# A mixture of experts on one core: rows moved by indirect DMA, experts in falling order, all low halves of the weights made by VectorE

## The chip, the cores and the metric

The kernel runs on one core of a Trainium2 chip. The metric is device time in microseconds (us), the median of several runs. Engines are named as in the profile: PE (TensorE's matrix multiplications; PEld its weight loads), DVE (VectorE), ACT (ScalarE), POOL (GpSimd), and SP (SyncE), which here only issues DMAs.

## The reference

One layer on x of 512 tokens by 512 channels, in float32: a cross-attention over 8192 context rows, a causal self-attention, and a mixture of eight experts, each added to x after a layer norm. This is the part of the reference that the change touches, a little shortened:

```
logits = einsum('bsd,de->bse', x, gate_w) + gate_b
scores = softmax(logits)
topk_s, topk_i = top_k(scores, 2)
dispatch = einsum('bske,bsk->bse', one_hot(topk_i), topk_s)
xf, wf = x.reshape(512, 512), dispatch.reshape(512, 8)
out = zeros_like(xf)
for i in range(8):
    wi = wf[:, i:i + 1]
    h = relu(xf * wi @ w1[i] + b1[i])
    y = h @ w2[i] + b2[i]
    out = where(wi > 0, y, out)
```

A later expert overwrites an earlier one, so each token keeps the result of one expert only: the higher index of its two. w1[i] is 512 x 2048 and w2[i] 2048 x 512. The layer's result is x + out.

## The kernel before

The program is a chain of blocks; all engines finish a block before the next one begins. In order: the cross-attention (about 825 us), `test_and_output` (lines 774 to 866, its output projection, during which SP loads the weights of the self-attention), `self_attention` (from line 918), the routing block of `feed_forward` (lines 1318 to 1453), its experts block (1492 to 1727), and a block in which SP stores the result (1799 to 1803).

**Routing.** SP issues seven small loads (1322 to 1328). DVE normalises x into `xn`, PE turns it and makes the logits in 32 small matmuls (1342) once all seven loads are in. A chain of some fifty small DVE instructions, each waiting for the one before (`then`), picks for each token its expert and weight, counts the tokens of each expert and lays the tokens out in tiles of 128 slots, each tile of one expert. Line 1438 writes `table`: the expert of every tile, and the number of tiles (8 in the profiled run: the 68 weight splits of line 1722 are 4 + 8 x 8). Only then does SP know the first expert and issue the loads of its weights (1333): eight chunks of 1 MB, four of w1 (512 columns each) and four of w2 (512 rows each). DVE meanwhile scales `xn` by the weights (1441), and ACT, POOL and DVE split it into a high half `xs_h` and a low half `xs_l`, so that three fast matmuls (high by high, high by low, low by high) give a product of nearly float32 accuracy.

**One tile of the experts.** Weights are split likewise: ACT makes the high half of a chunk (`wsplit_h`, line 1722) and DVE (1647) or POOL (1524) the low half, `wsplit_l` = raw minus high. POOL makes it for chunks 1, 3 and 7 (`POOL_LOW`), DVE for the other five. There are eight raw buffers and four buffers of each half. A raw buffer is loaded anew by SP (1503) when its low half has been made. The work of a tile, in the order in which each engine issues it:

- PE: for w1 chunk i = 1 to 3 a product of 12 matmuls (1571), and after each the four turns of the chunk before (`turn_h`, 1599); then the four w2 products of 12 matmuls each, with the gather (1555) and turning (1563) of the next tile's rows among them; the next tile's product for w1 chunk 0; and the scatter (1639). Gather and scatter are eight matmuls each with a 0/1 matrix (`perm`, `permT`), two for each of the four row groups of x.
- DVE: makes `permT` (1687) and the next `perm` (1653), then for i = 0 to 3 the low half of a w2 chunk and the split of the turned hidden values into `hT_h` (1681) and `hT_l` (1683); low halves of the next tile; the split of the next rows (1659, 1661); y = product + b2 (1702), its split (1704, 1706), and four additions of the scattered y to x (1709).
- ACT: copies each product out of PSUM (1746), makes eight high halves, applies relu and bias in four small pieces for each chunk (1738).
- POOL: three low halves, and the loads of b1 and b2 for the next tile (1542, 1546).

The order is written out by hand; engines wait on counting semaphores. At the end x lies in SBUF and SP stores it in one DMA.

Of the kernel before, what the change touches and what calls it, by code (L numbers as in the profile page):

```python
# [12 lines left out]
P = 128  # L13
# [7 lines left out]
EPS = 1e-5  # L21

# [749 lines left out]
def test_and_output(s, d, oacc, dacc, x_out, bad):  # L772
# [4 lines left out]
    with ExitStack() as ctx:  # L777
# [14 lines left out]
        wo_in, xb_in = sem("wo_in"), sem("xb_in")  # L792
        den_made, rec_done, div_done, o_ready, low_done, mid_done, min_done, sum_made, y_made, out_sum = \
            [sem(n) for n in ("den_made", "rec_done", "div_done", "o_ready_t", "low_done", "mid_done",
                              "min_done", "sum_made", "y_made_t", "out_sum_t")]
        with nc.Block() as block:

            @block.sync
            def _(sp):
# [30 lines left out]
            def _(pool):  # L830
# [3 lines left out]
                for t in range(NT):  # L834
                    pool.tensor_tensor(x[:, t, :], x[:, t, :], bo[:, :], ALU.add).then_inc(out_sum, 1)

# [421 lines left out]
def feed_forward(s, d, x, x_out):  # L1258

    nc, ps = s.nc, s.ps  # L1260
    E, HID = 8, 2048
    HC = HID // 512
    TILES = T // P + E
    with ExitStack() as ctx:
# [6 lines left out]
        xn = sb("xn3", [P, NT, C])  # L1271
        xh, xl = sb("xs_h", [P, NT, C], F32R), sb("xs_l", [P, NT, C], F32R)
        pos = sb("pos", [P, NT])
        slot = sb("slot", [P, 1])
        table = sb("table", [1, TILES + 1], I32)
        iota = sb("iota", [P, P])
        w1 = [sb(f"w1_{i}", [P, NC, 512]) for i in range(HC)]
        w2 = [sb(f"w2_{i}", [P, 4, C]) for i in range(HC)]
        b1, b2 = sb("b1", [P, HID // P]), sb("b2", [P, C])
        loaded, table_done = sem("r_loaded"), sem("table_done")  # L1280
# [3 lines left out]
        w1_d = d["w1"].rearrange("e (k p) h -> e p k h", p=P)  # L1284
        w2_d = d["w2"].rearrange("e (j p) n -> e p j n", p=P)

        def chunk(e, i):

            if i < HC:
                return w1_d[bass.ds(e, 1), :, :, i * 512:i * 512 + 512].squeeze(0)  # L1290
            return w2_d[bass.ds(e, 1), :, 4 * (i - HC):4 * (i - HC) + 4, :].squeeze(0)


        with ExitStack() as rc:
            def rb(name, shape, dt=F32):
                return rc.enter_context(nc.sbuf_tensor(name, shape, dt))

            xnT = rb("xnT3", [P, NC, T])
            gw, gb = rb("gate_w", [P, NC, E]), rb("gate_b", [P, E])
# [10 lines left out]
            step, lg_made, shifted, exped, rank_made, oh_ready, scaled, xh_done = \  # L1310
                [rc.enter_context(nc.semaphore(n)) for n in ("r_step", "lg_made", "shifted", "exped", "rank_made",
                                                             "oh_ready", "xw_scaled", "xh_done")]
# [5 lines left out]
            with nc.Block() as block:  # L1318

                @block.sync  # L1320
                def _(sp):
                    sp.dma_start(gw[:, :, :], d["gate_w"].rearrange("(k p) e -> p k e", p=P)).then_inc(loaded, 16)
                    sp.dma_start(gb[:, :], d["gate_b"].partition_broadcast(P)).then_inc(loaded, 16)
                    sp.dma_start(tri[:, :], d["tri"]).then_inc(loaded, 16)
                    sp.dma_start(iota[:, :], d["iota"].partition_broadcast(P)).then_inc(loaded, 16)
                    sp.dma_start(slot[:, :], d["slots"]).then_inc(loaded, 16)
# [3 lines left out]
                    sp.wait_ge(table_done, 1)  # L1330
                    e = sp.value_load(table[0:1, 0:1], min_val=0, max_val=E - 1)
                    for i in range(WC):
                        sp.dma_start(raw[i][:, :, :], chunk(e, i)).then_inc(w_in[i], 16)

                @block.tensor
                def _(pe):
                    s.ln.tensor_turn(pe, 2, xn)
                    pe.wait_ge(loaded, 112)
                    s.ln.wait_kept(pe, 1)
                    for t in range(NT):  # L1340
                        for k in range(NC):
# [8 lines left out]
                              stop=True).then_inc(rank_made, 1)  # L1350

                @block.scalar
                def _(act):
                    s.ln.scalar_roots(act, 2)
                    s.ln.scalar_keep(act, 2, xnT)
                    act.wait_ge(shifted, 1)
                    act.activation(ex[:, :, :], tmp[:, :, :], ACT.Exp).then_inc(exped, 1)
                    for t in range(NT):

                        act.wait_ge(scaled, t + 1)  # L1360
                        act.copy(xh[:, t, :], xn[:, t, :]).then_inc(xh_done, 1)

                @block.gpsimd
                def _(pool):
                    for t in range(2):
                        pool.wait_ge(xh_done, t + 1)
# [472 lines left out]
```

## Time and profile before

| | us |
|---|---|
| median of 3 runs (1340.37 to 1344.44) | 1342.46 |
| the profiled execution, its own time | 1332.43 |
| its span in the profile | 1330.8 |
| routing block begins | 998.7 |
| experts block begins | 1035.5 |
| first product of the first tile begins | 1044.5 |
| store of the result is issued | 1326.1 |

Over the whole span PE is busy for 88%, DVE 83%, ACT 64%, POOL 23%. The busy time of PE is modelled from pipelined matmuls, so it overstates how full PE is. In a row of the timeline or of the groups, the name left of the arrow is what is written, the name on the right what is read; "[8.07 <-PEq L1318]" is idle time ahead of an instruction and what ended it.

### The profile page before, as it was taken

The page shows a single profiled execution, that of the slowest core. Times are in us where ns is not written, and L with a number is a line of the kernel's source. Part 1 is how long each engine was busy: PE and PEld are TensorE (multiplying, and loading weights), DVE is VectorE, ACT ScalarE, POOL GpSimd, SP SyncE. Part 2 cuts the span into 40 slices and gives each one's busy share as a digit, 9 for nine tenths or more (in the row PEclk, how much of TensorE's full clock was granted, in tenths as well). Part 3 has the DMA queues.
Part 4 walks back from the last instruction along what each step waited for, and adds up shares of the span by engine and source line. Part 5 has one row for each costly group of instructions (what it writes and reads, how often), then busy time and mean ns, then how long its engine had stood idle before and what let it go on. Part 6 is the DMA issues. An engine that isn't in the chain of part 4 may idle for free. (4 is left out here: it accounts for less than half of the span.)

```text
span 1330.8 us, 17811 instructions
## 1 busy us (share of the span) xinstructions
PE 1174.5 (88%) x6018; PEld 734.2 (55%) x6018; DVE 1109.1 (83%) x1027; ACT 852.2 (64%) x1126; POOL 308.2 (23%) x153
## 2 busy tenths in 40 slices
PE   5699999999999999999999997486772698888885
PEld 3455555555555555555555542275532576666664
DVE  4488988898988898988889888946955789999997
ACT  3277777777777777777777775215721666666663
POOL 2010010010010011001001001425710534444444
PEclk9899999999999999999999999787886899999999
DMA  7844344434434334434433331448002967767671
GB/s 223 207 102 119 79 104 119 99 97 108 115 95 112 101 87 118 116 77 107 118 96 95 87 95 39 168 80 174 1 0 89 353 244 264 261 246 262 245 244 47
DMA packets 96198, 179.35 MB, mean 135 GB/s; under 512 B 12112, under 2 KB 12640, under 8 KB 96160
## 3 DMA queue, kind: packets, MB, share of 16 engines
q1 hardware_dynamic: 94192, 173.29, 45.3%
q0 software_dynamic: 1968, 5.58, 1.8%
q8 instruction: 21, 0.34, 0.1%
q14 instruction: 17, 0.14, 0.0%
HBM read 97.04 MB, written 2.10 MB: 74 GB/s over the span
## 5 line engine op out<-in xcount | busy, mean ns | idle before, releaser
L519 DVE TENSOR_TENSOR den_acc<-den_acc,probs 128x2048 f32<-128x2048 f32 x192 | 456.1, 2376 | 94.5 <-ACT probs L398 87.8
L398 ACT ACTIVATE probs<-psum 128x1024 f32<-128x1024 f32 x384 | 382.5, 1027 | 189.4 <-PE psum L300 177.8
L300 PE MATMUL psum<-wide,k_stack 128*128 128x512 f32 x1024 | 337.3, 412 | 17.8 <-DMA wide<-qh 10.7
L300 PEld LDWEIGHTS psum<-wide,k_stack 128*128 128x128 f32 x1024 | 172.5, 189 | 177.1 <-issue 105.6
L169 POOL TENSOR_TENSOR ctx_l<-ctx_raw,ctx_h 128x512 fp32r<-128x512 f32 x48 | 80.7, 1684 | 628.6 <-ACT ctx_h L402 628.6
L337 PE MATMUL psum<-probs,v 128*32 128x512 f32 x1536 | 191.1, 600 | 0.0
L1722 ACT CAST wsplit_h<-w 128x2048 fp32r<-128x2048 f32 x68 | 129.2, 1917 | 58.1 <-PE psum L1571 58.0
L1524 POOL TENSOR_TENSOR wsplit_l<-w,wsplit_h 128x2048 fp32r<-128x2048 f32 x26 | 133.2, 5124 | 140.2 <-ACT wsplit_h L1722 140.1
L519 DVE TENSOR_TENSOR den_acc<-den_acc,x 128x2048 f32<-128x2048 f32 x64 | 153.0, 2390 | 0.1
L398 ACT ACTIVATE x<-psum 128x1024 f32<-128x1024 f32 x128 | 126.5, 1025 | 0.0
L1647 DVE TENSOR_TENSOR wsplit_l<-w,wsplit_h 128x2048 fp32r<-128x2048 f32 x42 | 102.6, 2443 | 0.5 <-ACT wsplit_h L1722 0.4
L283 PE MATMUL psum<-wv_h,ctx_h 128*128 128x512 f32 x192 | 76.1, 396 | 12.7 <-DVE wv_l L479 11.9
L337 PEld LDWEIGHTS psum<-probs,v 128*32 128x32 f32 x1536 | 36.9, 108 | 85.2 <-issue 84.9
L1681 DVE CAST hT_h<-hf 128x512 fp32r<-128x512 f32 x32 | 79.7, 2491 | 0.0
L1571 PE MATMUL psum<-wsplit_h,hT_h 128*128 128x512 f32 x128 | 55.0, 430 | 27.1 <-DVE hT_l L1683 26.6
L283 PE MATMUL psum<-wv_h,ctx_l 128*128 128x512 f32 x192 | 75.9, 396 | 0.0
L286 PE MATMUL psum<-ctx_h,wk_h 128*128 128x512 f32 x192 | 75.8, 395 | 0.0
L283 PE MATMUL psum<-wv_l,ctx_h 128*128 128x512 f32 x192 | 75.6, 394 | 0.0
L286 PE MATMUL psum<-ctx_l,wk_h 128*128 128x512 f32 x192 | 75.5, 393 | 0.0
L286 PE MATMUL psum<-ctx_h,wk_l 128*128 128x512 f32 x192 | 75.2, 392 | 0.0
L337 PE MATMUL psum<-x,v 128*32 128x512 f32 x512 | 66.6, 592 | 0.0
L1571 PE MATMUL psum<-wsplit_h,xg_h 128*128 128x512 f32 x132 | 54.6, 413 | 7.6 <-DVE xg_l L1661 3.7
(215 smaller groups left out, 1713.5 us busy)
## 6 DMA issues: line engine op xcount, KB each, us to landing
w<-in_w SPq DMA_DIRECT2D x68, 1024.0 KB, 7.1
k_stack<-k_split SPq DMA_DIRECT2D x512, 128.0 KB, 2.7
ctx_raw<-in_ctxT SPq DMA_DIRECT2D x16, 768.0 KB, 4.6
b<-in_b POOLq DMA_DIRECT2D x9, 256.0 KB, 3.4
wide<-qh SPq DMA_DIRECT2D x8, 256.0 KB, 7.0
q_stack_s<-qh_s SPq DMA_DIRECT2D x8, 256.0 KB, 5.3
q_stack_s<-ql_s SPq DMA_DIRECT2D x8, 256.0 KB, 5.7
k_stack_s<-khl_s POOLq DMA_DIRECT2D x8, 256.0 KB, 11.1
```

The costliest lines, as they stand in the source:

```text
L169: pool.tensor_tensor(cl[par][:, k, :], craw[:, k, :], ch[par][:, k, :].bitcast(F32), ALU.subtract).then_inc(cl_done, 1)
L283: last = pe.matmul(bank(ps, 6), c[:, k, cols], w[:, k, :], start=(m == 0), stop=(m == 8))
L286: last = pe.matmul(bank(ps, 7), w[:, k, cols], c[:, k, :], start=(m == 0), stop=(m == 8))
L300: last = pe.matmul(sbank(j), ks[:, g, j, c * P:c * P + P], qs[:, j, g, :], start=True, stop=True)
L337: last = pe.matmul(ps[D * j:D * j + D, (4 + g % 2) * 512:(5 + g % 2) * 512], vb[par][:, c, hd:hd + D], pr[i % RING][:, j, :], start=(c == ...
L398: act.activation(pr[i % RING][:, 2 * pair:2 * pair + 2, :], ps[:, pair * 1024:pair * 1024 + 1024], ACT.Exp).then_inc((ea_done, eb_done)[pa ...
L519: dve.tensor_tensor(dacc[:, g, :, :], dacc[:, g, :, :], pr[i % RING][:, :, :], ALU.add).then_inc(den_added, 1)
L1524: pool.tensor_tensor(wl[i % WS][:, :, :], raw[i][:, :, :], wh[i % WS][:, :, :].bitcast(F32), ALU.subtract).then_inc(wl_pool, 1)
L1571: mm = pe.matmul(out, x[a][:, xcols, :], w[b], start=(first and m == 0), stop=(last and m == 2))
L1647: dve.tensor_tensor(wl[i % WS][:, :, :], raw[i][:, :, :], wh[i % WS][:, :, :].bitcast(F32), ALU.subtract).then_inc(wl_dve, 1)
L1681: dve.tensor_copy(hT[0][:, part, :], hf[i % 2][:, :, :]).then_inc(hh_kept, 1)
L1722: act.copy(wh[i % WS][:, :, :], raw[i][:, :, :]).then_inc(wh_done, 1)
```

## The change

1. **Tiles.** Experts are laid out from the highest to the lowest. Expert 7 always has at least one tile (a `memset` of 1), so the first expert is known without the table. SP issues its four w1 chunks first of all in the routing block, ahead of the small loads, and the four w2 chunks later; their first high and low halves are made within the routing block. All chunks come from one array `w12`, in which a chunk is contiguous (8 KB a partition, where a run was 2 KB).
2. **Rows.** In the routing block SP stores x and xn to HBM. DVE and PE make a table of slots: the token of each slot, where to write it, and its weight. In the experts block POOL fetches the 128 rows of xn for a tile, and the 128 rows of x that the result is added to, and writes the 128 result rows to `out`, each by one indirect DMA of 256 KB. ACT scales the fetched rows by their weights. The matmuls of gather and scatter, perm, permT, the additions to x, the splits of xn and y, and the block that stores the result are gone.
3. **Low halves.** DVE makes all eight of a tile, POOL none.
4. **Biases.** They are split into halves in `test_and_output` and stored to HBM; POOL fetches two rows of b1 and b2 a tile, and PE adds them by one matmul ahead of each product (five a tile). The relu then is one ACT instruction for a chunk straight into `hT_h`, and `hT_l` one DVE instruction from PSUM.

The diff, cut to its core:

```diff
@@ test_and_output
+                for b, name, n in zip(braw, ("b1", "b2"), wide_b):
+                    sp.dma_start(b[:, :], d[name].rearrange("e (q c) -> (e q) c", c=n)).then_inc(bias_in, 16)
+                sp.wait_ge(bias_low, 2)
+                for half, part in enumerate((bh, bl)):
+                    for b, b_d, n in zip(part, (s.b1_d, s.b2_d), wide_b):
+                        sp.dma_start(b_d[half].rearrange("e (q c) -> (e q) c", c=n), b[:, :].bitcast(F32))\
+                          .then_inc(s.bias_out, 16)
+                sp.wait_ge(s.bias_out, 64)
...
+                for i in range(2):
+                    pool.wait_ge(bias_high, i + 1)
+                    pool.tensor_tensor(bl[i][:, :], braw[i][:, :], bh[i][:, :].bitcast(F32), ALU.subtract)\
...
+                act.wait_ge(bias_in, 32)
+                for i in range(2):
+                    act.copy(bh[i][:, :], braw[i][:, :]).then_inc(bias_high, 1)
@@ feed_forward, routing block
+                    for i in range(HC):
+                        sp.dma_start(raw[i][:, :, :], d["w12"][E - 1, i, :, :, :]).then_inc(w_in[i], 16)
                     sp.dma_start(gw[:, :, :], d["gate_w"].rearrange("(k p) e -> p k e", p=P)).then_inc(loaded, 16)
...
+                    sp.dma_start(x_d.rearrange("(t p) c -> p t c", p=P), x[:, :, :]).then_inc(rows_out, 16)
                     sp.dma_start(iota8[:, :], d["iota"][0:E].partition_broadcast(P)).then_inc(loaded, 16)
                     sp.dma_start(iotaT[:, :], d["iota"][0:TILES].partition_broadcast(P)).then_inc(loaded, 16)
-                    sp.wait_ge(table_done, 1)
-                    e = sp.value_load(table[0:1, 0:1], min_val=0, max_val=E - 1)
-                    for i in range(WC):
-                        sp.dma_start(raw[i][:, :, :], chunk(e, i)).then_inc(w_in[i], 16)
+                    sp.wait_ge(s.ln.xn_done, 3 * NT)
+                    sp.dma_start(xn_d.rearrange("(t p) c -> p t c", p=P), xn[:, :, :]).then_inc(rows_out, 16)
+                    for i in range(HC, WC):
+                        sp.dma_start(raw[i][:, :, :], d["w12"][E - 1, i, :, :, :]).then_inc(w_in[i], 16)
+                    sp.wait_ge(rows_out, 32)
...
-                    pe.wait_ge(loaded, 112)
+                    pe.wait_ge(loaded, 128)
...
+                    for i in range(2):
+                        high(act, 0, i, False)
                     act.wait_ge(shifted, 1)
                     act.activation(ex[:, :, :], tmp[:, :, :], ACT.Exp).then_inc(exped, 1)
+                    for i in range(2, HC):
+                        high(act, 0, i, False)
...
+                    for t in range(NT):
+                        dve.tensor_scalar(put[:, t, :], iota[:, :], place[:, t:t + 1], None, ALU.is_equal)\
+                           .then_inc(put_done, 1)
+                    low(dve, 0, 2)
+                    dve.wait_ge(slots_made, 1)
...
@@ feed_forward, experts block
+                    with pool.Fori(0, tiles(pool)) as it:
+                        pool.tensor_copy(read_now[:, 1:2], read_at[:, bass.ds(it, 1)]).then_inc(place_now, 1)
+                        pool.tensor_copy(write_now[:, :], write_at[:, bass.ds(it, 1)]).then_inc(place_now, 1)
+                        pool.wait_ge(scaled, it + 2)
+                        pool.tensor_copy(read_now[:, 0:1], read_at[:, bass.ds(it + 1, 1)]).then_inc(place_now, 1)
+                        pool.tensor_copy(weight_now[:, :], weight[:, bass.ds(it + 1, 1)]).then_inc(place_now, 1)
+                        pool.wait_ge(place_now, it * 4 + 6)
+                        step()
+                        pool.indirect_dma_start(res[:, :], **at(x_d, 1)).then_inc(before_in, 16)
+                        pool.indirect_dma_start(xr[:, :], **at(xn_d, 0)).then_inc(rows_in, 16)
+                        following = biases(bass.ds(it + 1, 1))
+                        pool.wait_ge(w2_used, it * HC + HC + 1)
+                        load_biases(*following)
+                        pool.wait_ge(y_done, it + 2)
+                        pool.indirect_dma_start(out, bass.IndirectOffsetOnAxis(ap=write_now[:, 0:1], axis=0), y[:, :],
+                                                None, bounds_check=T - 1, oob_is_err=False).then_inc(out_done, 16)
+                        pool.wait_ge(out_done, it * 16 + 16)
...
+                        pe.matmul(bank(ps, i % 2), pick[:, :], brow[:, i * 512:i * 512 + 512], start=True, stop=False)
                         split_ready(it, i)
...
                         for i in range(HC):
-                            if i < HC - 1:
-                                low(it, HC + i)
+                            low(dve, it, HC + i)
                             split_h(i)
-                        low(it + 1, 0)
-
+                        low(dve, it + 1, 0)
+                        low(dve, it + 1, 1)
                         keep(it + 1)
                         dve.wait_ge(w2_used, it * HC + 2 * HC)
...
+                        dve.tensor_tensor(y[:, :], bank(ps, 4), res[:, :], ALU.add).then_inc(y_done, 1)
+                        low(dve, it + 1, 2)
+                        low(dve, it + 1, 3)
```

## Rows read from the trace of the kernel before

**Rows 1.** The chain of waits, in order of time: start, us, what.

```profile
1084.46 3.20 DVE wsplit_l L1647
...
1237.24 4.81 DVE hT_h L1681
...
1253.12 3.16 DVE wsplit_l L1647
...
1321.70 2.28 DVE wsplit_l L1647
```

**Rows 2.** Groups by line and form, 1084.46 to 1320: busy us, mean ns.

```profile
L1524 POOL TENSOR_TENSOR wsplit_l<-w,wsplit_h 128x2048 fp32r<-128x2048 f32 x22 | 111.8, 5082 | 125.2 <-ACT wsplit_h L1722 125.1
L1722 ACT CAST wsplit_h<-w 128x2048 fp32r<-128x2048 f32 x55 | 104.5, 1917 | 53.0 <-PE psum L1571 53.0
L1647 DVE TENSOR_TENSOR wsplit_l<-w,wsplit_h 128x2048 fp32r<-128x2048 f32 x35 | 83.8, 2395 | 0.0
L1681 DVE CAST hT_h<-hf 128x512 fp32r<-128x512 f32 x28 | 73.6, 2629 | 0.0
...
L1683 DVE TENSOR_TENSOR hT_l<-hf,hT_h 128x512 fp32r<-128x512 f32 x28 | 19.4, 693 | 1.0
...
L1746 ACT COPY hs<-psum 128x512 f32<-128x512 f32 x27 | 16.1, 595 | 28.2 <-PE psum L1571 28.2
...
L1546 POOL DMA_DIRECT2D b<-in_b x7 | 4.0, 566 | 0.0
```

**Rows 3.** POOL's timeline around 1237: start, us, what, idle time before.

```profile
1236.85 4.91 POOL L1524 TENSOR_TENSOR wsplit_l<-w,wsplit_h 128x2048 fp32r<-128x2048 f32 x1
```

**Rows 4.** PE's timeline in the first tile.

```profile
1044.51 0.50 PE L1571 MATMUL psum<-wsplit_h,xg_h 128*128 128x512 f32 x1 [1.64 <-DVE xg_l L1661]
...
1050.68 0.60 PE L1599 MATMUL psum<-ident,hs 128*128 128x128 f32 x4
1051.04 0.48 PE L1571 MATMUL psum<-wsplit_h,xg_h 128*128 128x512 f32 x1
1051.36 0.39 PE L1571 MATMUL psum<-wsplit_l,xg_h 128*128 128x512 f32 x1
...
1053.42 0.39 PE L1571 MATMUL psum<-wsplit_l,xg_h 128*128 128x512 f32 x1
```

**Rows 5.** Stretches: busy PE, PEld, DVE, ACT, POOL; granted clock, DMA share, GB/s.

```profile
1038.00:1042.00 4.00, 4.00 (x9) 2.39 (x8) 1.99 (x1) 1.33 (x2) 0.00 (x0) 0.50 1.05 385
1118.36:1151.47 33.11, 29.43 (x133) 22.83 (x132) 30.99 (x31) 21.61 (x29) 16.35 (x6) 1.00 0.75 262
```

**Rows 6.** Timeline of the routing stage and the start of the experts.

```profile
998.71 0.37 SPq L1322 DMA_DIRECT2D gate_w<-in_gate_w  x1
...
1005.64 4.63 PE L1342 MATMUL psum<-gate_w,xnT 128*128 128x8 f32 x32 [1.05 <-DMA iotaT<-in_iota]
...
1021.68 0.17 DVE L1438 CAST table<-tabf 1x13 int32<-1x13 f32 x1
...
1035.65 0.48 DVE L1665 MEMSET pos_row<- 128x512 f32 x1 [8.07 <-PEq L1318]
```

**Rows 7.** Line 1333, the first eight weight loads: ns min/median/max, first and last start.

```profile
L1333 SPq DMA_DIRECT2D w<-in_w x8: 372/812/4488, 1022.6 to 1030.6; - x8
...
DMA to landing us min/median/max: 5.0/12.4/16.8
```

**Rows 8.** DMA issues by line: count, size of each, median us to landing.

```profile
b<-in_b POOLq DMA_DIRECT2D x9, 256.0 KB, 3.4
...
wo_s<-in_WoT_s SPq DMA_DIRECT2D x1, 1024.0 KB, 16.5
```

**Rows 9.** Timeline of the output projection's block: SP's last load, DVE's last instruction.

```profile
830.04 5.05 SPq L805 DMA_DIRECT2D wo_s<-in_WoT_s  x1
...
853.48 0.15 DVE L859 TENSOR_SCALAR bad<-psum 128x1 int32<-128x1 f32 x1
```

**Rows 10.** Timeline of the last tile: its y.

```profile
1315.52 0.68 DVE L1702 TENSOR_TENSOR y<-psum,b 128x512 f32<-128x512 f32 x1
```

More of the change, by code:

```diff
@@ L1350, in _ @@
                               stop=True).then_inc(rank_made, 1)
+                    for t in range(NT):
+                        pe.wait_ge(put_done, t + 1)
+                        last = pe.matmul(ps[:, 1536:1536 + 2 * TILES], put[:, t, :],
+                                         what[:, t, :, :].rearrange("p a b -> p (a b)"),
+                                         start=(t == 0), stop=(t == NT - 1))
+                    last.then_inc(slots_made, 1)
                 @block.scalar
@@ L1377, in then @@
                         dve.wait_ge(step, n[0])
+                    for c in cum:
+                        dve.memset(c[:, :], 0.0)
                     s.ln.vector_normalise(dve, 2, x, xn)
                     s.ln.vector_keep(dve, 2, xnT)
+                    for i in range(2):
+                        low(dve, 0, i)
                     dve.wait_ge(lg_made, 1)
@@ L1548, in _ @@
                 @block.tensor
                 def _(pe):
-                    def gather(it):
-                        pe.wait_ge(perm_done, it * NT + NT)
-                        for t in range(NT):
-                            for i, part in enumerate((xh, xl)):
-                                last = pe.matmul(bank(ps, 5), perm[:, t, :], part[:, t, :],
-                                                 start=(t == 0 and i == 0), stop=(t == NT - 1 and i == 1))
-                        last.then_inc(xr_made, 1)
@@ L1577, in split_ready @@
-                        pe.wait_ge(lows[0], it * lows[1] + low_order(i))
-                    gather(0)
-                    pe.wait_ge(diag_done, NT)
-                    pe.matmul(bank(ps, 4), s.ones[:, :], y[:, :], start=True, stop=True).then_inc(posB_made, 1)
+                        pe.wait_ge(wl_done, it * WC + i + 1)
                     turn_x(0)
                     def first_product(it, i):
+                        if i == 0:
+                            pe.wait_ge(b_in, it * 32 + 32)
@@ L1633, in _ @@
                         first_product(it + 1, 0)
-                        pe.wait_ge(pt_kept, it + 2)
-                        pe.wait_ge(yl_done, it + 1)
-                        for t in range(NT):
-                            for i, part in enumerate((yh, yl)):
-                                last = pe.matmul(bank(ps, sc_bank[t]), permT[:, t, :], part[:, :],
-                                                 start=(i == 0), stop=(i == 1))
-                            last.then_inc(sc_made, 1)
                 @block.vector
                 def _(dve):
-                    def low(n, i):
-                        dve.wait_ge(wh_done, n * WC + i + 1)
-                        dve.tensor_tensor(wl[i % WS][:, :, :], raw[i][:, :, :], wh[i % WS][:, :, :].bitcast(F32),
-                                          ALU.subtract).then_inc(wl_dve, 1)
-                    def place(it):
-                        for t in range(NT):
-                            dve.tensor_scalar(perm[:, t, :], iota[:, :], pos[:, t:t + 1], None, ALU.is_equal)\
-                               .then_inc(perm_done, 1)
                     def keep(it):
@@ L1733, in _, with relu @@
+                    act.copy(hs[0][:, 0:1], x[:, 0, 0:1]).then_inc(w2_used, HC)
+                    scale(0)
                     with act.Fori(0, tiles(act)) as it:
-                        def relus(i):
+                        def relu(i):
                             act.wait_ge(ht_made, it * HC + i + 1)
-                            for q in range(4):
-                                j = 4 * i + q
-                                last = act.activation(hf[i % 2][:, q, :],
-                                                      ps[:, (2 + i % 2) * 512 + q * P:(2 + i % 2) * 512 + q * P + P],
-                                                      ACT.Relu, bias=b1[:, j:j + 1])
-                            last.then_inc(hf_kept, 1)
@@ L1796, in layer @@
         attention.close()
[L1797 to L1804 removed]
+        feed_forward(s, d, x1, out)
 def kernel(**inputs):
```

307 lines of the change are left out of this document (141 added, 166 removed).

## The prediction

> **What bounds the kernel now.** I read the chain of waits first, because the shares of the whole span mix a long attention, which the change does not touch, with the experts. The experts' stretch of the chain is almost all DVE, and it repeats: from 1084.46 to 1321.70 lie seven tiles, 33.9 us each [rows 1]. The stretches view says the same of one tile: of 33.1 us DVE is busy for 31.0, PE for a modelled 29.4, ACT for 21.6, and the DMA share is 0.75 [rows 5]. The groups show what is odd about DVE's work. The cast to hT_h takes 2629 ns on average and hT_l, of the same shape, 693 [rows 2]. One such cast ran from 1237.24 for 4.81 us [rows 1], while a POOL low half ran from 1236.85 for 4.91 [rows 3]: both end within 0.3 us, so the cast was held until POOL had done. The first low half of a tile can be held too, 3.16 us against 2.28 for a free one [rows 1]. Twenty-eight casts cost 73.6 us in seven tiles [rows 2], some 10 us a tile, and two of a tile's four are held. So DVE bounds the experts, and in part only because POOL works beside it.
>
> **The steady tile.** I count what each engine has to do in a tile afterwards.
> - **PE.** Within a product matmuls follow at (1053.42 - 1051.36) / 9 = 0.229 us, a group of four turns takes 1051.04 - 1050.68 = 0.36, and the first matmul of a group costs 1051.36 - 1051.04 = 0.32, 0.09 more than the others [rows 4]. 96 product matmuls give 22.0, five bias matmuls of the same width 1.1, five groups of turns 1.8, eight group starts 0.7: 25.6 us. Gather and scatter, 16 matmuls or 3.7 us, are gone.
> - **DVE.** Eight low halves at 2.28 [rows 1] are 18.2 us; seven instructions of 512 columns (four hT_l, two for the rows, one y) at 0.69 [rows 2, 10] are 4.8: 23.0. Three more low halves (6.8) come in; the held casts, perm, permT, the splits of y and the additions to x go.
> - **ACT.** Eight casts at 1.92 and nine short ones (copies, relus, the scaling) at 0.60 [rows 2]: 20.7.
> - **DMA.** Eight chunks of 1.049 MB and three row transfers of 0.262 MB are 9.18 MB, at the 385 GB/s that the trace reaches when weights are all it moves [rows 5], 23.8 us.
>
> PE is the longest, with DMA and DVE close under it. A timetable from the same durations, PE starting w1 chunk 1 at 0, has two places without slack. ACT's cast for the next chunk 1 waits for w2 chunk 1, over at 16.4, and the scaling behind it ends at 19.1, where PE wants to turn the next rows at 19.2. DVE ends the split of those rows at 22.2, where PE wants it at 22.4. Elsewhere halves are 0.6 us or more ahead, and a raw buffer has some 20 us from its low half to its next use. For these two I add 0.8 (bounds 0 and 3): **26.4 us a tile** against 33.9.
>
> DMA is where a page speaks against this. The Trainium skill (DMA: Bandwidth & Descriptors, Where 436 GB/s comes from) gives about 358 GB/s as what HBM lets one core have; by that 9.18 MB would take 25.6 us, a dead heat with PE. The trace has 385 GB/s [rows 5], above that figure, so I stay with the row.
>
> **Ahead of the first tile** the change loses time. In the output projection's block the bias loads queue behind the weights, whose last lands at 830.04 + 16.5 = 846.5 [rows 8, 9]; two ACT copies, two POOL subtractions and four stores follow, and the block now ends just after 853.5 [rows 9]. It may be hidden or add up to 3 us; I take 1.
>
> The routing block begins at 998.7, and the logits start at 1005.64, when the last small load lands [rows 6]. Now 4 MB of weights and a store of 1 MB stand ahead of that load on SP's queue. Eight such loads issued together landed from 5.0 us after issue for the first to 1030.6 + 16.8 = 1047.4 for the last, in the order of issue, about 2.7 us each [rows 5, 7]. So five more megabytes give 999.7 + 5.0 + 4 x 2.7 = 1015.5, and eight small loads between 1.5 and 6.9 us (what seven took from 998.7 to 1005.64 [rows 6]); I take 3.5: the logits start at 1019, 13.4 late. The early splits of two chunks hide in that wait. Logits (4.63) and the chain to the table (1010.27 to 1021.85 [rows 6], less four memsets) end at 1034.9. Then come some 20 small DVE instructions at 0.22 (the chain's 11.6 us over some fifty) and one low half, 6.7 us: 1041.6, and with the change of blocks 1042.2. Before, that point was 1035.65; DVE had sat idle for 8.07 us ahead of it [rows 6], because SP's last issue of weights began at 1030.6 and took 4.5 us [rows 7]. That stall goes, but DVE's own chain is late in its place.
>
> From there to the first product: POOL's small copies 1.0, issue of the gather. No row has an indirect DMA; the nearest is POOL's plain load of 128 rows, 0.57 us [rows 2]. Reading indices can add to that; I take 1.2, bounds 0.6 and 4. Landing 3.4 [rows 8], scaling 0.6, turning 0.6, two row splits 1.4, semaphores 0.4: 8.6 us, so 1050.8 against 1044.51 [rows 4]. The bias rows come by the same queue and land no later. PE then starts from rest. From 1038 to 1042 it was granted 0.50, the 1.2 GHz level, though busy throughout after an idle stretch, and in the full tile 1.00, 2.4 GHz [rows 5]; before, the gather paid for that, now the first product does: up to 2 us, taken 1.7. The first tile counts from 1052.5, and with the block of the biases from 1053.5.
>
> **The sum.** Eight tiles at 26.4 are 211.2, and y of the last ends 1.0 later: 1265.7. Behind it: scatter issue 1.2, landing 3.4 to 5 (say 4), end of the block and the program 1.3: 1272.2. Before, y ended at 1316.2 [rows 10] and the span at 1330.8. So 58.6 us go: from the first product to the last y 271.7 become 212.2, the end's 14.6 become 6.5, and the start adds 9.0. Against the profiled execution's own 1332.43 that is 1273.8. That execution ran 10 us under the median of the runs shown; the same 58.6 off 1342.46 gives 1283.9, and **I predict 1284 us**. A measurement of this kernel can tell about 0.3%, 4 us, from no change.
>
> **Rivals.**
> - **The fetch chain becomes the bound (0.14).** POOL scatters tile n, waits for the landing, and only then fetches rows for tile n+2, which PE turns before it ends tile n+1. One turn of that circle is three issues, five small copies, two landings, and scaling, turning, w2 chunk 3 and y together 5.1. With 1.2 an issue, 1.5 for the copies and landings of 3.4 that is 17 us, well hidden. But POOL's small operations may have to wait for DVE's low halves, which now fill 18.2 of 26 us: a low half at a tile's start was held by POOL [rows 1], and the reverse is likely. With a low half (2.28) ahead of each issue and landings of 5 the circle is 10.4 + 3.8 + 10 + 5.1, 29.3 us: eight tiles give +23, 1307. The Trainium skill (SBUF — State Buffer, Who interferes with whom) says that a VectorE instruction with two SBUF inputs and a GpSimd instruction that reads SBUF exclude each other, the second waiting for the first; the held low half agrees.
> - **DMA becomes the bound (0.07).** Rows scattered over HBM and 93% use may lower the rate. Midway between 385 and the 262 of today's tile [rows 5], 9.18 MB take 28.4 us: +16, 1300. Against it: at 262 the share is only 0.75.
> - **The start is not late (0.08).** If the small loads do not queue behind the weights, DVE's chain begins 13 us earlier: 1271. The landing times in order of issue speak against it [rows 7].
> - **Slower (0.04).** Landings of the row transfers behind queued weights set the circle. All is lost at 26.4 + 58.6 / 8 = 33.7 us a tile. A circle with held issues has 19.3 us of other work, so from landings of (33.7 - 19.3) / 2 = 7.2 us on the kernel is slower than before; first weights behind a backlog took up to 16.8 [rows 7]. At 10 us a tile is 39.3: 1387. Against it, POOL's 256 KB bias loads landed in 3.4 with weights beside them [rows 8].
> - **It moves nothing (0.02):** the circle at just 33 us, 1337.
>
> The forecast itself, PE-bound tiles and a late start, has 0.65. Its own range is 1274 to 1295 (tiles of 25.6 to 27.5, the start 4 us either way). For 8 in 10 I reach over the early start, the DMA bound and most of the fetch chain: 1267 to 1307. Faster by over 0.3%: 0.94; within: 0.02; slower: 0.04.
>
> **What would show it.** After: no DVE instruction of 512 columns above 0.8 us in the experts; tiles of 26 to 27 us; a chain of PE matmuls there, not of DVE; the logits starting near 1019 behind a DMA of the small tables; the experts block near 1042; the end some 7 us behind the last y. I am wrong if the chain shows POOL or its DMAs (the fetch circle), if the DMA share is at 1 with ACT's casts waiting for weights, or if the logits start near 1006.

## The result and the profile after

The changed kernel takes 1282.89 us (median of 4 runs, 1280.08 to 1284.78), the kernel before 1341.41 in the runs beside it (1333.45 to 1344.44): a ratio of 0.957, interval 0.952 to 0.962. The forecast was 1284, between 1267 and 1307. The profiled execution of after took 1281.39 us, its span 1279.7. I read it in the order of the prediction.

The chain of waits, in order of time (start, us, what), the longer pieces of two of its tiles:

```profile
1113.00 7.18 DMA out<-y,write_now
1121.01 2.05 issue
1124.02 0.98 issue
1125.00 8.28 DMA rows<-xn_d,read_now
1133.37 0.73 ACT rows_weighted L1728
1134.80 2.79 PE psum L1636 x12
1137.82 2.78 PE psum L1636 x12
...
1160.68 2.80 PE psum L1636 x12
1165.29 7.77 DMA out<-y,write_now
```

DVE's low halves, which made up the chain before [rows 1], are gone from it. What stands there is of two kinds. From 1113 to 1134.80 it is the fetch circle: landing of the scatter (`out<-y`), POOL's steps, landing of the gather (`rows<-xn_d`), the scaling. From 1134.80 to 1160.68 it is PE's products, one after the other. Of the seven tiles from y to y, the chain goes round the circle in five and through PE alone in two.

Y of the first and of the last tile, from the timeline:

```profile
1085.41 0.69 DVE L1719 TENSOR_TENSOR y<-psum,rows_before 128x512 f32<-128x512 f32 x1 [0.66 <-PE psum L1636]
...
1270.69 0.69 DVE L1719 TENSOR_TENSOR y<-psum,rows_before 128x512 f32<-128x512 f32 x1 [0.67 <-PE psum L1636]
```

(1270.69 - 1085.41) / 7 = 26.47 us a tile. The stretches view of a tile that PE nearly fills and of one that the circle stretches (busy PE, PEld, DVE, ACT, POOL; granted clock, DMA share, GB/s):

```profile
1085.41:1111.38 25.97, 25.89 (x123) 20.91 (x122) 22.45 (x16) 19.95 (x18) 9.30 (x10) 1.00 0.94 358
1163.67:1191.02 27.35, 25.90 (x123) 20.89 (x122) 22.54 (x16) 19.83 (x18) 8.96 (x10) 1.00 0.91 338
```

Against [rows 5] PE's work fell from 29.4 to 25.9 and DVE's from 31.0 to 22.5, and DMA rose from 0.75 to 0.91 and 0.94. The groups of seven tiles answer to [rows 2] (busy us, mean ns, idle before):

```profile
L1319 DVE TENSOR_TENSOR wsplit_l<-w,wsplit_h 128x2048 fp32r<-128x2048 f32 x56 | 127.5, 2286 | 1.4 <-ACT wsplit_h L1315 1.4
L1315 ACT CAST wsplit_h<-w 128x2048 fp32r<-128x2048 f32 x56 | 107.1, 1913 | 14.5 <-PE psum L1636 14.4
...
L1707 DVE SCALAR_TENSOR_TENSOR hT_l<-psum,hT_h 128x512 fp32r<-128x512 f32 x28 | 19.3, 690 | 16.5 <-ACT hT_h L1736 16.5
...
...
L1609 POOL DMA_INDIRECT rows<-xn_d,read_now x7 | 16.5, 2351 | 2.1 <-issue 2.1
...
L1618 POOL DMA_INDIRECT out<-y,write_now x7 | 15.3, 2192 | 70.2 <-DVE y L1719 70.2
```

No low half is held any more (mean 2286), and DVE's instructions of 512 columns take 0.69 us. The start, from the timeline of the routing and of the first tile:

```profile
1003.44 2.01 SPq L1363 DMA_DIRECT2D w<-in_w  x4
...
1020.21 7.00 PE L1387 MATMUL psum<-gate_w,xnT 128*128 128x8 f32 x32 [10.52 <-DMA iotaT<-in_iota]
...
1038.18 0.16 DVE L1493 CAST table<-tabf 1x13 int32<-1x13 f32 x1
...
1044.55 0.53 POOL L1588 MEMSET rows_weighted<- 128x512 f32 x1 [38.00 <-POOLq L1358]
...
1045.30 14.22 SPq L1554 DMA_DIRECT2D w<-in_w  x4
...
1046.04 1.10 POOL L1595 DMA_INDIRECT rows<-xn_d,read_now  x1 [0.48 <-POOL weight_now L1593]
...
1053.48 0.72 ACT L1728 ACTIVATE rows_weighted<-rows,weight_now 128x512 f32<-128x512 f32 x1 [8.72 <-DMA rows<-xn_d,read_now]
...
1056.88 0.80 PE L1648 MATMUL psum<-bias_rows,pick_rows 128*128 128x512 f32 x1 [1.51 <-DVE xg_l L1696]
```

The logits wait for the last small load, behind the weights, as forecast: they start 16.8 us after the routing begins, against 6.9 before [rows 6]. The first product starts 53.4 after it, against 45.8 [rows 4].

### The profile page after: what moved, and what is told of

Read it like the earlier page. It is cut to its first block and busy times, and to the rows that moved or that the text cites. A ratio compares the mean times of both kernels' runs of the same rounds, so it can differ in the third digit from the quotient of the medians.

```text
span 1279.7 us, 17494 instructions
## 1 busy us (share of the span) xinstructions
PE 1148.6 (90%) x5929; PEld 718.9 (56%) x5929; DVE 1034.8 (81%) x917; ACT 836.3 (65%) x1028; POOL 241.7 (19%) x198
## 5 line engine op out<-in xcount | busy, mean ns | idle before, releaser
L301 PE MATMUL psum<-wide,k_stack 128*128 128x512 f32 x1024 | 338.2, 413 | 17.1 <-DMA wide<-qh 10.5
L1319 DVE TENSOR_TENSOR wsplit_l<-w,wsplit_h 128x2048 fp32r<-128x2048 f32 x68 | 154.7, 2286 | 9.2 <-ACT wsplit_h L1315 9.2
L1315 ACT CAST wsplit_h<-w 128x2048 fp32r<-128x2048 f32 x68 | 129.8, 1912 | 16.5 <-PE psum L1636 16.4
L388 ACT ACTIVATE k_split<-psum,cols 128x512 fp32r<-128x512 f32 x64 | 43.9, 686 | 18.5 <-PE psum L287 18.5
L1636 PE MATMUL psum<-wsplit_l,xg_h 128*128 128x512 f32 x132 | 53.0, 402 | 0.0
L1636 PE MATMUL psum<-wsplit_h,xg_l 128*128 128x512 f32 x132 | 52.8, 400 | 0.0
```

Source lines behind the costliest of these rows:

```text
L301: last = pe.matmul(sbank(j), ks[:, g, j, c * P:c * P + P], qs[:, j, g, :], start=True, stop=True)
L388: act.activation(khl[g % 2][:, 0, :], bank(ps, 7), ACT.Identity, bias=s.bk[:, g:g + 1]).then_inc(kh_kept, 1)
L1315: act.copy(wh[i % HC][:, :, :], raw[i][:, :, :]).then_inc(wh_done, 1)
L1319: dve.tensor_tensor(wl[i % HC][:, :, :], raw[i][:, :, :], wh[i % HC][:, :, :].bitcast(F32), ALU.subtract).then_inc(wl_done, 1)
L1636: mm = pe.matmul(out, x[a][:, xcols, :], w[b], start=False, stop=(last and m == 2))
```

## The experiments

Where two executions are compared, I count from the start of the routing block: before, 332.1 us lay between it and the end of the span; after, 276.3.

**VectorE makes all low halves, in the kernel before.** The third part of the change alone.

```diff
-        POOL_LOW = (1, HC - 1, WC - 1)
+        POOL_LOW = ()
...
-                            if i < HC - 1:
-                                low(it, HC + i)
+                            low(it, HC + i)
                             split_h(i)
                         low(it + 1, 0)
+                        low(it + 1, 1)
...
                         low(it + 1, 2)
+                        low(it + 1, 3)
```

> The kernel before with the third part of the change alone: VectorE makes all eight low halves of a tile, GpSimd none. Theory (GpSimd's low halves held VectorE's casts into hT_h): no cast of 512 columns takes over 0.8 us, which gives back about 9 us of a tile; three low halves more cost 6.8. So tiles of 31 to 32 us instead of 33.9, and a time of 1320 to 1330, VectorE busy without a gap. Rival (the held casts are VectorE's own cost, or their time is needed anyway by another chain): tiles of 38 to 41 us, 1375 or more.

One run: 1310.09 us, tiles of 30.74. The group of the casts, and one tile from y to y in the stretches view:

```profile
L1673 DVE CAST hT_h<-hf 128x512 fp32r<-128x512 f32 x28 | 11.8, 420 | 0.0
```

```profile
1139.14:1169.88 30.74, 28.82 (x132) 22.91 (x132) 28.63 (x33) 21.53 (x30) 1.09 (x2) 1.00 0.79 281
```

The same 28 casts took 73.6 us before [rows 2] and take 11.8 here: 8.8 us a tile come back, more than the 6.8 that three more low halves cost. So an engine that is given 6.8 us more work becomes faster, because POOL no longer stops it. The rest of the 3.2 us by which the tile falls is small: the other five low halves are no longer held (2395 ns to 2284 on average, 0.6 us a tile), and y no longer waits for PE (4.0 us in seven tiles before). The tile came out 0.3 us under the expected 31 to 32 and the time 10 under; that surplus was not traced. DVE was expected to be busy without a gap, and works for 28.63 us of the 30.74. From the routing to the end 304.8 us remain: this part alone is 27 of the 56 us. The other three parts together are the rest: against this run the changed kernel takes 28.2 us less from the first product to the last y (214.5 against 242.7) and 6.5 less from there to the end, and its first product begins 6.1 later; the three were not tried one by one.

**Three low halves back to GpSimd, in the changed kernel.**

```diff
                         following = biases(bass.ds(it + 1, 1))
+                        low(pool, it, WC - 1)
...
                         load_biases(*following)
+                        low(pool, it + 1, 1)
...
+                        low(pool, it + 1, HC - 1)
                         pool.wait_ge(out_done, it * 16 + 16)
...
-                            low(dve, it, HC + i)
+                            if i < HC - 1:
+                                low(dve, it, HC + i)
                             split_h(i)
                         low(dve, it + 1, 0)
-                        low(dve, it + 1, 1)
...
-                        low(dve, it + 1, 3)
```

> The changed kernel with the low halves of chunks 1, 3 and 7 given back to POOL, everything else kept. Theory (a POOL low half excludes DVE's low halves, which read two SBUF tiles, and fills POOL beside the row fetches): three low halves of about 5 us each hold DVE's for up to 4 us each, so DVE needs 11.4 + 3 x 4 + 5 = 28 us a tile, and POOL's copies and fetches start late: 28 to 31 us a tile against 26.5, in all 1295 to 1320 us. Rival (the low halves' engine does not matter once the held casts are gone): 26.5 a tile, 1280 to 1285. Second rival (it costs what it cost before the change): 33 a tile, 1335.

One run: 1302.59 us, tiles of 29.1 ((1287.20 - 1083.58) / 7). The groups of seven tiles:

```profile
L1322 DVE TENSOR_TENSOR wsplit_l<-w,wsplit_h 128x2048 fp32r<-128x2048 f32 x35 | 122.5, 3499 | 32.5 <-ACT wsplit_h L1315 32.5
...
L1322 POOL TENSOR_TENSOR wsplit_l<-w,wsplit_h 128x2048 fp32r<-128x2048 f32 x22 | 104.8, 4763 | 9.1 <-ACT wsplit_h L1315 9.0
```

DVE has three low halves less and is held in those that it keeps: 3499 ns against 2286 on average. ACT now makes hT_h, so the casts that were held before are gone, and the hold moves to the low halves themselves. One of 5.28 us began at 1089.03 under a POOL low half that ended at 1092.16, and ended 2.15 behind it. The Trainium skill (SBUF — State Buffer, Who interferes with whom) states this exclusion of a VectorE instruction with two SBUF inputs and a GpSimd instruction that reads SBUF; these runs agree. Three of the 35 took over 10 us:

```profile
1102.89 10.35 DVE L1322 TENSOR_TENSOR wsplit_l<-w,wsplit_h 128x2048 fp32r<-128x2048 f32 x1 [1.11 <-ACT wsplit_h L1315]
```

This one was held across two POOL low halves, from 1100.76 to 1105.42 and from 1106.48 to 1111.07, and ended 2.17 behind the second. Behind these three PE waited for DVE's split of the rows, 10.7 us in all, and then ran at a granted 0.68, 0.50 and 0.61 for some 4.4 us: the next products took 3.79, 5.08 and 4.33 us instead of 2.79, and the bias matmul ahead of them 1.4 us more in all. Together that is 16.9 of the 18.3 us by which the seven tiles grew.

**Fetches that don't wait for the scatter.** POOL fetches the next rows as soon as `rows` is free; the wait for the landing moves to where `write_now` is written anew.

```diff
                         pool.tensor_copy(read_now[:, 1:2], read_at[:, bass.ds(it, 1)]).then_inc(place_now, 1)
-                        pool.tensor_copy(write_now[:, :], write_at[:, bass.ds(it, 1)]).then_inc(place_now, 1)
...
+                        if not isinstance(it, int):
+                            pool.wait_ge(out_done, it * 16)
+                            step(1)
+                        pool.tensor_copy(write_now[:, :], write_at[:, bass.ds(it, 1)]).then_inc(place_now, 1)
...
                         pool.wait_ge(y_done, it + 2)
                         pool.indirect_dma_start(out, bass.IndirectOffsetOnAxis(ap=write_now[:, 0:1], axis=0), y[:, :],
                                                 None, bounds_check=T - 1, oob_is_err=False).then_inc(out_done, 16)
-                        pool.wait_ge(out_done, it * 16 + 16)
```

> The changed kernel, but POOL fetches the rows of the next tile before it waits for the landing of the scatter; that wait now stands ahead of the next scatter. It takes some 7 us out of the fetch circle and nothing from PE. Theory (PE's own 25.9 us and the fetch circle's 26 to 27.3 tie): tiles of 25.9 to 26.1 without waits for rows, the 4 us in which PE waited for rows go, total 3 to 6 us less: 1277 to 1280. Rival (PE alone bounds the tile): no change, 1281 to 1285. Second rival (the circle alone bounds it, PE has slack): tiles of 24 to 25, total 10 to 15 less.

Median of 4 runs: 1274.4 us (1272.91 to 1278.95), ratio to the kernel before 0.949 (0.946 to 0.952). Every tile takes the same 25.7. One of them in the stretches view, and the chain's shares from 1100 to 1200:

```profile
1109.40:1135.13 25.73, 25.73 (x123) 20.90 (x122) 22.44 (x15) 19.82 (x18) 9.95 (x12) 1.00 0.94 355
```

```profile
by line: PE psum L1646 86.6%; PE psum L1670 6.9%; PE psum L1658 3.7%; PE psum L1638 1.9%; PE psum L1682 0.9%
```

PE is busy for all of the tile, and the chain is nothing else. So 25.73 is PE's own floor, and what the changed kernel has above it, 0.74 us a tile, 5.2 in seven, is the fetch circle. The total is 2.6 under the expected 1277 to 1280: of the 6.8 us between the two profiled executions 4.8 lie behind the routing's begin and 1.9 ahead of it (1001.50 against 1003.44), where the code is the same.

**Fetches 2.2 us later.** A `memset` of 2560 columns on POOL ahead of the two fetches.

```diff
                         pool.wait_ge(place_now, it * 4 + 6)
                         step()
+                        pool.memset(junk[:, :], 0.0)
                         pool.indirect_dma_start(res[:, :], **at(x_d, 1)).then_inc(before_in, 16)
```

> The changed kernel with a memset of 2560 columns (2.2 us) on POOL in each tile ahead of the two row fetches: 2.2 us more in the fetch circle, none on another engine's path. Theory (tie, the circle already at 26 to 27.3): every tile about 2 us longer, 28.3 to 28.7, total 1294 to 1300. Rival (PE alone bounds, rows come early): under 0.5 us a tile, total 1281 to 1286.

One run: 1300.02 us, tiles of 29.35. The waits from the first y to the last (us in total, times, longest):

```profile
ACT rows_weighted L1730 <- DMA rows<-xn_d,read_now: 18.9, 6, 4.1
```

2.2 us on POOL cost 2.9 a tile, more than the expected 1.8 to 2.2. A kernel bound by PE alone would have hidden them. The excess over 2.2 comes with longer issues: the gather's issue rose from a mean of 2351 ns to 2717 and that of `rows_before` from 1031 to 1463, as they fall elsewhere among DVE's low halves (the last section shows that these hold them).

**The early fetch without bias matmuls.** It leaves the biases out of the result; their loads stay.

```diff
-                        pe.matmul(bank(ps, i % 2), pick[:, :], brow[:, i * 512:i * 512 + 512], start=True, stop=False)
...
-                        pe.matmul(bank(ps, 4), pick[:, :], brow[:, HID:], start=True, stop=False)
```

> The early fetch without the five bias matmuls of a tile, so the biases are left out of the result; everything else, the loads of the biases too, stays. Theory (with the fetches early PE alone sets the tile): five matmuls of 0.23 us less, tiles of 24.5 to 24.8 us instead of 25.74, 9 us less in all, 1263 to 1267. Rivals: a limit of about 358 GB/s for the core's memory traffic would keep a tile's 9.18 MB at 25.6 us; ACT's and VectorE's timetable would keep it at 25 to 25.7: 1270 to 1275.

One run: 1269.21 us. The total missed its window because the routing began at 1004.94 here and at 1001.50 in the early fetch; from there to the end it is 262.6 against 271.5, 8.9 less. Two of its tiles:

```profile
1110.18:1134.88 24.70, 24.70 (x118) 19.89 (x117) 22.35 (x16) 19.86 (x18) 12.29 (x12) 1.00 0.96 367
...
1184.30:1209.00 24.70, 24.70 (x118) 19.87 (x117) 22.35 (x16) 19.83 (x18) 12.28 (x12) 1.00 0.98 376
```

The tile falls by 1.03 us, 0.21 for each matmul. DMA moved 376 GB/s in the second stretch, and in the changed kernel 425 from 1006 to 1014, where SP's first chunks arrive. The Trainium skill (DMA: Bandwidth & Descriptors, Where 436 GB/s comes from) gives about 358 GB/s as HBM's limit for one core and about 435 as that of the SBUF ports. These runs, on one core, exceed the first and not the second.

**Small loads first.** All small loads go ahead of the weights and of the store of x; the early high halves move behind the logits, and DVE's low halves of chunks 1 and 2 behind the routing.

```diff
-                    for i in range(HC):
-                        sp.dma_start(raw[i][:, :, :], d["w12"][E - 1, i, :, :, :]).then_inc(w_in[i], 16)
                     sp.dma_start(gw[:, :, :], d["gate_w"].rearrange("(k p) e -> p k e", p=P)).then_inc(loaded, 16)
...
                     sp.dma_start(iotaT[:, :], d["iota"][0:TILES].partition_broadcast(P)).then_inc(loaded, 16)
+                    for i in range(HC):
+                        sp.dma_start(raw[i][:, :, :], d["w12"][E - 1, i, :, :, :]).then_inc(w_in[i], 16)
```

> The changed kernel with SP's order in the routing block turned round: the eight small loads first, then four weight chunks, the two stores of rows, four chunks; the first splits move behind the routing on ACT, and on DVE chunks 1 and 2 into the experts block, where DVE waits for rows anyway. Theory (the logits wait because small loads queue behind 5 MB): logits start some 7 us after the block's begin instead of 16.8, and run 4.7 us instead of 7.0 because PE has not rested so long; the experts block starts 33 instead of 41 us after it, or a little earlier; total 9 to 13 us less, 1270 to 1274. Rival (the weights land too late for the first tile then): the first tile waits as long as is gained, 1280 to 1285.

Median of 4 runs: 1276.62 us (1272.78 to 1279.38), ratio 0.950 (0.947 to 0.953), short of the expected 1270 to 1274. The logits start 8.5 us after the routing begins and the experts block 32.8 after it, 8.3 earlier than in the changed kernel. The logits took 6.99 us, and not the expected 4.7, though PE had rested for only 2.7 ahead of them. But the first product starts at 48.6, only 4.8 earlier. The timeline of POOL at the head of the experts says why:

```profile
1037.79 4.49 DVE L1319 TENSOR_TENSOR wsplit_l<-w,wsplit_h 128x2048 fp32r<-128x2048 f32 x2
...
1038.42 1.71 POOL L1588 COPY read_now<-read_at 128x1 int32<-128x1 int32 x1 [0.17 <-POOL rows_weighted L1584]
...
1040.07 2.25 POOL L1589 COPY weight_now<-slot_weight 128x1 f32<-128x1 f32 x1
...
1042.61 1.10 POOL L1591 DMA_INDIRECT rows<-xn_d,read_now  x1 [0.28 <-POOL weight_now L1589]
```

Two copies of one column, 0.18 us when free, stand behind the two low halves of DVE until 1042.3; the gather is issued 4.9 us into the block instead of 1.5. A gain of 8 us was given back in part by a new hold.

**The first gather ahead of the weights.** SP holds its first four loads of the experts block until the gather has landed.

```diff
                     following = expert(slice(1, 2))
+                    sp.wait_ge(rows_in, 16)
                     for i in range(HC):
                         load(following, i, 0)
```

> The changed kernel with SP's first four weight loads of the experts block held until the first gather has landed. Theory (the gather's landing of 7.4 us is time behind SP's weights, which are issued 0.7 us ahead of it): it lands 3 to 4.5 us after its issue, the first product begins 8 to 9.5 us after the experts block instead of 12.4, and the time falls by up to 3 us, unless weights for the second tile come late. Rival (7 us is what an indirect fetch of 128 rows costs here by itself): landing 6.5 to 7.5 us, first product at 12 to 13, 1281 to 1286.

One run: 1280.37 us. From the timeline:

```profile
1044.80 1.10 POOL L1596 DMA_INDIRECT rows<-xn_d,read_now  x1 [0.49 <-POOL weight_now L1594]
...
1048.35 0.72 ACT L1729 ACTIVATE rows_weighted<-rows,weight_now 128x512 f32<-128x512 f32 x1 [4.84 <-DMA rows<-xn_d,read_now]
```

The fetch takes 3.55 us from issue to use with no weights beside it, against 7.44 in the changed kernel (1046.04 to 1053.48), and the first product starts 8.45 us into the block instead of 12.3. The theory of the landing holds, yet nothing of the 3.9 us is left: from the routing to the end it is 276.9 us, and the tiles take 27.02. They go by the fetch circle (ACT waited for `rows` six times, four times in the changed kernel). In both kernels one small POOL operation a tile is held by a low half, for about 2.2 us, so that is not the difference. Why the circle is longer here stays open; both are single executions, and the four runs of the changed kernel lie 4.7 us apart.

**Early fetch and small loads first together.** Both edits above, and DVE's low halves of chunks 1 and 2 wait until POOL has issued the gather.

```diff
+                    dve.wait_ge(place_now, 3)
                     low(dve, 0, 1)
                     low(dve, 0, 2)
                     keep(0)
```

> The changed kernel with the fetches freed from the landing of the scatter (as in the early fetch) and the small loads ahead of the weights (as in small loads first), and with VectorE's low halves of chunks 1 and 2 held back until GpSimd has issued the gather. Theory (the two gains are independent, and the gather was issued 3.4 us late in small loads first because GpSimd's copies stood behind VectorE's low halves): tiles of 25.7 us, gather issued 1.5 to 2 us after the experts block begins, first product 44 to 46 us after the routing begins (53.4 in the changed kernel, 48.6 with small loads first), a time of 1265 to 1269. Rival (the gather's landing of 7 us or PE's wait for the low halves takes the place of the late issue): first product at 48 to 50, 1269 to 1273.

Median of 4 runs: 1266.15 us (1263.97 to 1267.27), ratio 0.945 (0.941 to 0.948): faster than the change by 17 us of the medians, and the fastest kernel here. From its timeline:

```profile
1037.42 0.53 POOL L1584 MEMSET rows_weighted<- 128x512 f32 x1 [29.45 <-POOLq L1358]
...
1038.93 1.10 POOL L1591 DMA_INDIRECT rows<-xn_d,read_now  x1 [0.50 <-POOL weight_now L1589]
...
1043.89 0.72 ACT L1737 ACTIVATE rows_weighted<-rows,weight_now 128x512 f32<-128x512 f32 x1 [6.26 <-DMA rows<-xn_d,read_now]
...
1047.30 0.80 PE L1654 MATMUL psum<-bias_rows,pick_rows 128*128 128x512 f32 x1 [1.51 <-DVE xg_l L1702]
```

The gather goes out 1.5 us into the block and is there 4.96 later, with one chunk of weights ahead of it instead of three. The first product starts 42.4 us after the routing begins (routing at 1004.87), 11 earlier than in the changed kernel and below the expected 44 to 46, and the tiles take 25.7. From the routing to the end it is 260.1 us.

## Why the prediction was right, and where it was not

**Direction and mechanism: right.** POOL's low halves held DVE, and without them DVE's tile falls. Both runs that move only these low halves say so: 33.9 to 30.74 us a tile in the kernel before, 26.47 back to 29.1 in the changed one.

**PE, DVE and ACT of a tile: right.** PE's floor is 25.73 (forecast 25.6), five bias matmuls 1.03 (1.1), DVE 22.5 (23.0), ACT 19.9 (20.7).

**The 0.8 us above PE's 25.6: right size by luck, wrong cause.** "For these two I add 0.8", I wrote of ACT's cast and DVE's split of the rows. With the fetches early both stand as before, and the tile is PE's 25.73: they cost nothing. The 0.74 us are the fetch circle, which the prediction called "17 us, well hidden" and else a rival at 29.3 a tile. It is neither. The mis-sized term is the issue and landing of a fetch or scatter: 1.2 + 3.4 us were taken, the 3.4 from bias loads beside 262 GB/s (and counted there from the start of the issue). Between y at 1191.02 and the next at 1217.47 the circle is: 1.62 until the scatter is issued, 7.28 until it has landed, 4.83 of POOL's steps, 8.22 until the rows are there, 4.50 of scaling, turning, last product: 26.45, a tie with PE. Of the 9.4 above the forecast 17, 6.3 lie in the two landings with their issues (15.5 against 9.2), 2.1 in POOL's steps, where one small copy is held by a low half, and 1.0 in the rest. The rival at 29.3 had landings of 5 behind the issues, and they took 5.1 and 6.0; but it held all three issues, at 3.5 each, and they took 2.2, 1.0 and 2.2. The rival "slower" was to decide from landings of 7.2 on; the longest on the chain, 9.36 with an issue of 2.35, is 7.0 in its terms. So five of seven chains show the sign that I had named for being wrong, DMAs in the place of PE, at 5 us in all instead of 23.

**DMA as a bound** did not come, even with the 24.70 us tile; **a start that is not late** did not either, as the logits wait for a small table behind the weights.

**The start.** From the routing's begin:

| us | forecast | measured |
|---|---|---|
| to the logits | 20.3 | 16.8 |
| logits | 4.6 | 7.0 |
| to the table | 11.3 | 11.1 |
| to the experts block | 7.3 | 6.2 |
| to the first product | 8.6 | 12.3 |
| cold clock in that product | 1.7 | 2.1 |

The small loads came behind the weights as the step said, but sooner. SP issued the store of x at 1012.72 and the last small load at 1013.75; the us to landing are:

```profile
x_d<-x SPq DMA_DIRECT2D x1, 1024.0 KB, 7.1
...
iotaT<-in_iota SPq DMA_DIRECT2D x1, 6.0 KB, 6.4
```

So the store, the last of the five megabytes, landed 16.4 us after the routing's begin, where 16.8 was forecast. The mis-sized term is the 3.5 us for the small loads: the last of them landed 0.3 behind the store. The logits took 7.00 us at a granted 0.50, the 1.2 GHz level, behind 10.5 us in which PE idled; but they took as long in the kernel before with only the low halves moved, after an idle of 1.4. So these 2.4 us are not the change's: the profiled execution of before, granted 0.83 from 1005 to 1010, is the only one of the ten traced whose logits took less than 6.99. The step to the first product failed by issue and landing, again 4.6 against 7.4, which is 2.8 of its 3.7 us. The first product took 4.87 us where later ones take 2.79.

The biases cost nothing that can be seen, where 1 us was taken. The block that holds them ends at 854.4 and its counterpart at 853.5 [rows 9], or 853.7 in the other execution of the unchanged block; but it also began later, and from SP's first load to that end all three take 27.6. The routing begins at 1003.44 and, with that unchanged code ahead of it, at 1003.60. The 998.71 of [rows 6] belongs to an execution in which PE was granted 0.95 from 980 to 1003, against 0.85 in the changed kernel and 0.79 in that other one.

**The end: 6.5 forecast, 8.3 measured.** The scatter is issued 0.9 behind y and takes 3.4 to land, less than the 5.2 forecast. But from there to the end of the span it is 4.0 us, not 1.3, and no instruction of an engine shows in them; what fills them stays open. The issue itself, 2.19 us, stands beside low halves of a tile that never comes. The DMA issues of the last 10 us, and of the whole execution:

```profile
out<-y,write_now POOLq DMA_INDIRECT x1, 3.4
```

```profile
rows<-xn_d,read_now POOLq DMA_INDIRECT x9, 7.9
...
out<-y,write_now POOLq DMA_INDIRECT x8, 7.2
```

The same scatter lands in 3.4 us at the end, where no weights move, and in 7.2 in the median: the weights beside it are worth 4 us.

**The sum.** From the routing to the end I expected 59.6 us less and got 55.8: the first product 1.3 later than forecast, the tiles with the cold clock 0.6, the end 1.8. That the medians differ by 58.5, so close to the 58.6 forecast, owes something to chance, as the profiled execution of before had the higher clock ahead of and in the routing; against it the profiled executions differ by only 51.0. Two slips in the working are small: the forecast's own range, with tiles of 27.5 and a start 4 us late, ends at 1297 and not 1295, and the eight loads of [rows 7] give 2.8 us a megabyte, not 2.7.

## What to carry to other kernels

Before an engine is relieved, look whether it works or is held: the same shape at 0.4 us and at 4.8 is the sign, and then moving work onto the held engine can make it faster. A circle of DMAs (store, wait, fetch) is to be priced with landings under the load that the change will bring, and a wait for a landing belongs at the instruction that reuses the buffer, not ahead of independent fetches. Loads that a chain of small instructions waits for go first on the queue, and a stage that begins with a fetch should not begin with loads or long instructions that hold it.

## What was not expected of the hardware

**Small POOL instructions and the issue of an indirect DMA are held by DVE's low halves.** From the timeline of the changed kernel:

```profile
1200.42 2.28 DVE L1319 TENSOR_TENSOR wsplit_l<-w,wsplit_h 128x2048 fp32r<-128x2048 f32 x1
...
1200.44 2.30 POOL L1601 COPY write_now<-write_at 128x1 int32 x1
...
1203.41 1.03 POOL L1608 DMA_INDIRECT rows_before<-x_d,read_now  x1 [0.16 <-issue]
...
1203.88 2.28 DVE L1319 TENSOR_TENSOR wsplit_l<-w,wsplit_h 128x2048 fp32r<-128x2048 f32 x1
...
1204.75 2.24 POOL L1609 DMA_INDIRECT rows<-xn_d,read_now  x1 [0.30 <-issue]
...
1207.34 2.28 DVE L1319 TENSOR_TENSOR wsplit_l<-w,wsplit_h 128x2048 fp32r<-128x2048 f32 x1
...
1207.93 0.56 POOL L1581 DMA_DIRECT2D bias_rows<-b_d  x1 [0.94 <-PE psum L1636]
```

A copy of one column, 0.18 us when free, took 2.30 and ended with the low half at 1202.7. The gather's issue took 2.24 beside a low half that ran until 1206.16, the issue of `rows_before` just ahead of it, which began 0.47 before that low half, 1.03. Not all of POOL is held: the issue of a bias load lies inside a low half in each of the seven tiles and takes 0.56 us, and the memset of the late fetch took 2.23 inside one from 1273.00 to 1275.31, as it did elsewhere. What is held here reads a column or an index from SBUF, what is not held does not; that this decides was not tested. The prediction had thought the hold likely and had put it into a rival only.

**A landing doubles beside the weights:** 3.4 to 3.6 us for 128 rows of 2 KB alone, 7.2 to 9.4 on the chain at a DMA share of 0.91 to 0.95 in the tile, each from the start of its issue. The scatter's issue takes 2.19 in both.
